# Three edits to the weight sums in the first stage of a decoder layer

### What does this kernel compute?

```python
def _act_quant(x):
    scale = QB / jnp.clip(jnp.max(jnp.abs(x), axis=-1, keepdims=True), 1e-05, None)
    q = jnp.clip(jnp.round(x * scale), -QB - 1, QB) / scale
    return x + jax.lax.stop_gradient(q - x)
def _weight_quant(w):
    scale = 1.0 / jnp.clip(jnp.mean(jnp.abs(w)), 1e-05, None)
    q = jnp.clip(jnp.round(w * scale), -1.0, 1.0) / scale
    return w + jax.lax.stop_gradient(q - w)
def _bitlinear(x, w):
    return jnp.einsum('...i,oi->...o', _act_quant(x), _weight_quant(w))
...
normed = _layernorm(hidden_states, ln_w, ln_b)
q = _bitlinear(normed, Wq)     # 1024 x 1024
k = _bitlinear(normed, Wk)     # 256 x 1024
v = _bitlinear(normed, Wv)     # 256 x 1024
# then rope on q and k, attention, _bitlinear(out, Wo), cross-attention, experts
```

### Which lines change?

Wk's two rows are lifted by the step (added, not taken off again) on GpSimd instead of rounded on VectorE; the step is taken off as the bias of ScalarE's sum of absolute values, one sum for each row. Wv is multiplied by its scale on ScalarE instead of GpSimd. Wq's total on TensorE is cut in two calls, and there are fewer filling matmuls. On VectorE, `largest(1)` stands behind Wk's step, and `turn_keys(1)` ahead of Wq's scale.

```diff
-WARM_FIRST, WARM_KEYS, WARM_REST, WARM_OUT = 5, 12, 18, 10
+WARM_FIRST, WARM_KEYS, WARM_REST, WARM_OUT = 5, 8, 8, 10
...
-            def total_q():
-                pe.wait_ge(scaled[WK], 1)
+            def total_q(first, last):
                 num = SUMS_ACT + 2
-                for i in range(num):
+                for i in range(first, last):
...
-            pe.wait_ge(summed_k, 1)
-            total(TOTAL_K, [wsum[:, 1:2]])
+            pe.wait_ge(summed_k, ROWS_K)
+            total(TOTAL_K, [wsum[:, 1 + j:2 + j] for j in range(ROWS_K)])
             transpose_act(1)
             fill(WARM_KEYS)
...
             transpose_act(2)
             fill(WARM_REST)
-            total_q()
+            pe.wait_ge(scaled[WK], 1)
+            total_q(0, SUMS_ACT)
+            total_q(SUMS_ACT, SUMS_ACT + 2)
             transpose_act(3)
...
-            act.wait_ge(nat_k_round, ROWS_K)
             act.wait_ge(summed_v, 1)
-            add_pair(nat_k[:], wsum[:, 1:2]).then_inc(summed_k, 1)
+            for j in range(ROWS_K):
+                act.wait_ge(lifted_k, j + 1)
+                act.activation(junk[:, j], nat_k[:, j, :], ACT.Abs, bias=fall_k[:, j:j + 1], accum_out=wsum[:, 1 + j:2 + j]).then_inc(summed_k, 1)
+            act.wait_ge(scaled[WV], 1)
+            act.activation(as_integers(Wt[:, :, KV:2 * KV]), raw_v[:], ACT.Copy, scale=wr[:, WV:WV + 1]).then_inc(rounded[WV], 1)
             lay_act(0)
...
+            def lift_keys(j):
+                pool.wait_ge(stepped_k, 1)
+                lift_row(pool, nat_k[:, j, :], step_k[:, j:j + 1]).then_inc(lifted_k, 1)
...
             refine_factors(1)
+            pool.wait_ge(nat_k_in, 16)
+            pool.wait_ge(guessed_k, 1)
+            for j in range(ROWS_K):
+                lift_keys(j)
             to_integers(0)
             to_integers(1)
-            pool.wait_ge(raw_v_in, 16)
-            divide(WV, raw_v[:], Wt[:, :, KV:2 * KV])
...
             largest(0)
-            largest(1)
...
-            round_keys(0)
+            dve.tensor_scalar(fall_k[:], step_k[:], -1.0, None, ALU.mult).then_inc(stepped_k, 1)
+            largest(1)
             token_scales(0)
-            round_keys(1)
...
             values_low(1)
+            turn_keys(1)
             scale_of(WQ, TOTAL_Q, D * D)
-            turn_keys(1)
```

More of the change, by code:

```diff
@@ L184, in project @@
         junk = sb("junk", [P, 2, D], BF16)
-        wsum = sb("wsum", [P, 2], F32)
+        wsum = sb("wsum", [P, 1 + ROWS_K], F32)
         wpart = sb("wpart", [P, SUMS_ACT + 2], F32)
@@ L189, in project @@
         step_k = sb("step_k", [P, ROWS_K], F32)
+        fall_k = sb("fall_k", [P, ROWS_K], F32)
         y_all = sb("y", [P, NT, D], F32)
@@ L231, in project @@
         q_full = sem("q_full")
-        guessed_k, guessed_o, nat_k_round = sem("guessed_k"), sem("guessed_o"), sem("nat_k_round")
+        guessed_k, guessed_o, stepped_k, lifted_k = sem("guessed_k"), sem("guessed_o"), sem("stepped_k"), sem("lifted_k")
         summed_last = sem("summed_last")
@@ L316, in total_q @@
                     mm = pe.matmul(psW[:, TOTAL_Q:TOTAL_Q + 1], ones[:], wpart[:, i:i + 1], start=(i == 0), stop=(i == num - 1))
-                mm.then_inc(totalled, 1)
+                if last == num:
+                    mm.then_inc(totalled, 1)
             def fill(num):
@@ L432, in sum_wq @@
                 else:
-                    act.wait_ge(summed_k, 1)
+                    act.wait_ge(summed_k, ROWS_K)
                 num = (chunks.stop - chunks.start) * D
@@ L605, in token_scales @@
                 ch.link(dve.tensor_scalar(sx[:, own], am[:, own], SHRINK, None, ALU.mult))
-            def round_keys(j):
-                round_row(dve, nat_k[:, j, :], step_k[:, j:j + 1]).then_inc(nat_k_round, 1)
             def scale_of(n, use, size):
```

### What did one profiled run look like?

The page is one execution under the profiler, slowest core; times in us unless marked ns, Lnnn a source line. Parts: engine busy times, 40 slices in busy tenths (PEclk is TensorE's granted clock), DMA queues, the critical chain, the costliest instruction groups (busy, mean ns, idle before and its releaser), DMA issues.

```text
span 246.7 us, 5545 instructions; the slowest of 8 cores (241.4 to 246.7 us)
## 1 busy us (share of the span) xinstructions
PE 213.0 (86%) x2184; PEld 138.8 (56%) x2184; DVE 192.5 (78%) x387; ACT 150.2 (61%) x243; POOL 138.6 (56%) x186
## 2 busy tenths in 40 slices
PE   5504999999759879999999988699989999999983
PEld 2103757343433446767676657448989885665551
DVE  0799968999677668999988899687977545585864
ACT  2153988663666989979887978754456554233120
POOL 0073735555899899455667687233889839003130
PEclk9999999999995877999999999999999999999999
DMA  6899999500789520334243059691000000000004
GB/s 151 302 317 331 316 319 319 193 0 0 191 208 305 154 88 5 89 97 164 85 127 113 25 137 320 234 288 49 1 3 3 3 0 0 3 0 4 0 0 171
DMA packets 11613, 31.56 MB, mean 128 GB/s; under 512 B 4162, under 2 KB 4546, under 8 KB 10948
## 3 DMA queue, kind: packets, MB, share of 16 engines
q1 hardware_dynamic: 11008, 31.07, 40.6%
q10 hardware_dynamic: 580, 0.14, 0.3%
HBM read 30.14 MB, written 1.05 MB: 126 GB/s over the span
## 4 chain that ended last, share of the span: by engine, by line
PE 44%; DVE 15%; ACT 7%; issue 3%; DMA 3%; SPq 1%; DVEq 0%; ACTq 0%
PE a_psO L1194 10%; PE a_psM L1194 5%; DVE a_lo L1693 4%; PE a_psM L1102 4%; PE a_psS L1130 3%; DMA a_mk<-mask 3%; PE a_psM L1220 3%; ACT a_pt L1440 2%; PE a_psC L1194 2%; ACT a_junk L1451 2%; DVE a_nm L1689 2%; PE a_psO L108 1%; PE a_psS L1265 1%; DVE a_pt L1741 1%; PE a_psO L1147 1%
## 5 line engine op out<-in xcount | busy, mean ns | idle before, releaser
L1623 POOL TENSOR_TENSOR a_lo<-a_pt 128x512 f16<-128x512 f32 x40 | 44.0, 1120 | 18.4 <-ACT a_pt L1440 17.9
L1689 DVE TENSOR_REDUCE a_nm<-a_psM 128x1 f16<-128x512 f32 x60 | 39.9, 688 | 9.3 <-PE a_psM L1102 8.8
L1440 ACT ACTIVATE a_pt<-a_psS 128x512 f32<-128x512 f32 x64 | 36.9, 591 | 10.9 <-PE a_psS L1130 10.4
L1102 PE MATMUL a_psM<-a_st 96*128 96x512 f16 x60 | 24.4, 418 | 3.9 <-DVE a_nm L1689 3.3
L1130 PE MATMUL a_psS<-a_st 97*128 97x512 f16 x64 | 25.8, 403 | 2.2 <-ACT a_pt L1440 1.4
L1147 PE MATMUL a_psO<-heads,a_lo 128*128 128x33 f16 x256 | 25.4, 178 | 1.7 <-issue 1.7
L1145 PE MATMUL a_psO<-heads,a_pt 128*128 128x33 f16 x256 | 25.7, 179 | 0.3 <-DVE xt L1701 0.3
L1145 PEld LDWEIGHTS a_psO<-heads,a_pt 128*128 128x128 bf16 x256 | 22.1, 98 | 7.0 <-issue 2.4
L1146 PE MATMUL a_psO<-heads,a_pt 128*128 128x32 f16 x256 | 25.4, 178 | 0.0
L1146 PEld LDWEIGHTS a_psO<-heads,a_pt 128*128 128x128 bf16 x256 | 21.0, 98 | 4.3 <-issue 0.5
L1147 PEld LDWEIGHTS a_psO<-heads,a_lo 128*128 128x128 f16 x256 | 20.7, 96 | 0.0
(11 more groups left out here) (303 smaller groups left out, 658.9 us busy)
## 6 DMA issues: line engine op xcount, KB each, us to landing
p_raw_q<-wqT SPq DMA_DIRECT2D x8, 512.0 KB, 23.2
a_raw<-woT SPq DMA_DIRECT2D x8, 512.0 KB, 3.6
xt<-x SPq DMA_DIRECT2D x4, 512.0 KB, 8.9
Wo<-wo_nat SPq DMA_DIRECT2D x4, 512.0 KB, 21.7
a_raw<-wq SPq DMA_DIRECT2D x4, 512.0 KB, 5.5
a_pt<-wout SPq DMA_DIRECT2D x4, 512.0 KB, 8.0
a_raw<-wout SPq DMA_DIRECT2D x3, 512.0 KB, 11.4
p_nat_k<-wk_nat SPq DMA_DIRECT2D x1, 1024.0 KB, 12.8
```

Of the source, the lines that this page charges most:

```text
L1102: pe.matmul(bank[:], st[0:96, g % ST_RING, 1 + pr, t * P:(t + 1) * P], st[0:96, g % ST_RING, 0, :], start=True, stop=True).then_inc(m_full, 1)
L1440: act.activation(pt[:, h % 3, c, :], psS[step % 2][:], ACT.Exp).then_inc(s_free, 1)
L1623: ins = pool.tensor_tensor(lo[:, h % 3, c, :], pt[:, h % 3, c, :], pt_hi[h % 3][:, c, :], ALU.subtract)
L1689: dve.tensor_reduce(nm[:, g % 2, t, pr:pr + 1], bank_of(w)[0][:], AX.X, ALU.max, negate=True).then_inc(m_free, 1)
```

### What were the times without the change?

| | before |
|---|---|
| median of 3 runs | 248.88 us (248.46 to 249.2) |
| the profiled execution, its time | 249.22 us |
| its span on the slowest core | 246.7 us |
| spans of the 8 cores | 241.4 to 246.7 us |
| mean granted clock of the cores | 0.965 to 1.000 |
| PE, DVE, ACT, POOL busy | 86%, 78%, 61%, 56% of the span |

### What happened to the run time?

Faster: a run takes 0.61% less time than it did.

The changed kernel takes 247.47 us (246.28 to 249.19, 15 runs) beside 248.97 us (248.33 to 250.67, 15 runs) of the kernel before: ratio 0.9939, 95% interval 0.992 to 0.9958. That is 1.5 us, or 0.6%, faster. The forecast was 248.4 us in a range of 246.9 to 250.0.

The account below looks back on a forecast made before the run. Wq's arrival bounds the first stage up to about 36.5 us, then VectorE to its end. VectorE losing its idle 0.39 us takes 0.4 us off 248.88, giving 248.5; predicted 248.4 us, between 246.9 and 250.0.

Parts of the forecast that it names:

- The one term of the sum: First stage, VectorE ahead of Wq's scale: a key tile turned first removes its idle 0.39 us, 0.4 us off 248.88.
- Wk's scale 0.3 us sooner: First stage: Wk's rows ready some 2 us sooner, but TensorE totals them behind the first transposes; scale perhaps 0.3 us sooner.
- With four sums totalled ahead: Wq's total on TensorE: only four matmuls left after the last sum, about 0.5 us; total near 37.9 us instead of 38.84.
- The way to slower, fewer fills: TensorE speeding up later, past the 16 projection matmuls, doubles these from 3.6 us; time near 250.5 us; slower overall 0.20.

### Why the prediction held, and what it missed

The change cut TensorE's filling matmuls from 12 and 18 to 8 and 8, moved Wk's rounding to GpSimd and ScalarE and Wv's scaling to ScalarE, cut the call that totals Wq in two, and on VectorE put a key turn ahead of Wq's scale. The kernel went from 248.97 to 247.47 us (ratio 0.9939, 0.992 to 0.9958). The forecast was 248.4 us, from a sum of 0.4 us gained in the first stage (which gives 248.5; the last 0.1 us has no term). The measured time lies in its range of 246.9 to 250.0 us, but the gain is over twice the forecast one, and most of it came by a way that the prediction doesn't name. That the number fell in the range is in part luck. The prediction thought a change within 0.3% the likeliest (0.45) and a faster kernel the next (0.35).

- **Main cause, missed.** Most of the gain comes from a shorter TensorE program. With 14 one-column matmuls put into an idle stretch of TensorE, which bring the number of instructions back and 0.5 us of TensorE's time where it waits anyway, the changed kernel went from 247.07 to 248.56 us, beside 249.06 us of the kernel before on the same chip. The other way round, the kernel before with its fills made half as many and twice as wide gained 0.35% (ratio 0.9965, 0.9933 to 0.9998) with nothing else changed.
- **Where that shows.** 0.5 to 0.7 us of it lie outside the spans of the cores: the time less the longest span is 2.3 to 2.5 us in the mean in every kernel with the old number of matmuls (1.8 to 3.0 us in single executions), and 1.8 us in every shorter one (1.76 to 1.87). The traces of the longer ones have, on most cores, an 18th load of 16 KB of TensorE's instructions, which starts 1.1 to 2.1 us behind the core's last instruction; the shorter ones have 17, the last one some 16 us ahead of the end. The rest lies in the spans: the mean core's span grew by 0.7 us with the 14 matmuls (243.30 to 243.99 us) and shrank by 0.65 us with the wide fills (245.23 to 244.58 us).
- **The one term of the sum, 0.4 us off: near the size, for another reason.** The prediction took VectorE's idle 0.39 us ahead of Wq's scale as what the key turn would fill. From ScalarE's last sum of Wq to the second stage's first load the mean core took 24.46 us before and 24.14 us after (24.17 us in a second trace), 0.3 us less; from the landing of Wq's last piece it was 25.6 and 25.4 us. The key turn is not what brings this: with the turn ahead of the scale but the old fills it was 24.39 us, and with fewer fills and the turn behind the scale 23.87 us, where VectorE had no wait on 7 of 8 cores (all from one execution each). That latter kernel took 247.13 us. What removes the wait is TensorE being ready sooner. The changed kernel padded back to the old length took 0.9987 and 0.9978 of the kernel before in two measurements, 0.3 to 0.6 us, with intervals that reach 1.0.
- **Wk's scale 0.3 us sooner: as forecast.** It came at 26.95 us before and 26.62 us after, on the mean core. On core 1 its sums were ready 1.5 us before TensorE got to them.
- **"With four sums totalled ahead": near in time, wrong in reason.** The two calls change nothing; the cut alone took 249.19 beside 249.03 us. TensorE reaches the sums in time because 10 of the 18 fills ahead of them are gone. The total ended 1.46 us behind the last sum before, and 0.66 us after (core 1); about 0.5 us was forecast. Over the 8 cores it was 0.8 to 2.5 us before, 0.7 to 0.9 us after, and 0.8 to 2.4 us in the changed kernel with the old fills. The scale itself came 0.2 us later on the mean core (39.41 and 39.63 us), where 0.5 us was forecast.
- **The way to slower, fewer fills: it happens, and cost less than forecast.** Fewer fills alone left the projections of Wk and Wv at mostly half rate on three of eight cores (5.4 to 6.0 us for 16 matmuls, not 3.6) and Wq's scale late there. That kernel was put near 250.5 us for this case and took 248.49 us. It ate the gain of the other five in the first stage, but these three were not the slow cores (spans of 241.8, 241.3 and 242.9 us, the longest being 247.5), so it doesn't explain why that kernel's longest span stayed (246.61 us, before 246.55). In the changed kernel the next 16 projections took 4.3 to 5.3 us on all cores, not 3.6 to 3.7. The three cores with 4.9 to 5.3 us had a granted clock of 0.5 during part of that stretch; no core of the kernels with the old fills' time, narrow or wide, had one there. It did not lengthen the stage: from Wq's scale, which comes ahead of them, to the first load all 8 cores took 22.00 to 22.02 us.

Two things stay open. The first is why the program's length moves the spans as well. In the traces the first load comes at 61.35 us in the changed kernel and at 61.43 us with the 14 matmuls, so what they lengthen lies in the second stage. The mean granted clock went from 0.986 to 0.983, which at 244 us is 1.4 us more at half rate. Over all the runs a core's span is 1.7 us longer for each 0.01 less of mean granted clock, so by that estimate 0.5 of the 0.7 us go with the clock; what ties the program's length to it was not tried. That the 14 matmuls act by their place, in a stretch where TensorE stood idle, was not tried either, but it can't be the reason in the kernel with the wide fills, which has nothing there and shows the same size. The longest spans say less than the mean ones: 1.1 us more with the 14 matmuls, 0.45 us less with the wide fills. The second is how the rest divides: fewer fills and the moved work bring more together than each alone (ratios 0.9974 and 1.0002 alone), and the fills' time in fewer instructions cost the changed kernel 1.1 us, with intervals of about 0.3% on each ratio.

### What carries over to other kernels?

Compare the time less the longest span before and after a change, not just the spans: a few instructions more or less on the longest engine can take a whole load of instructions in or out at the end, for 0.5 to 0.7 us here, and an edit that seems to be about something else gets the credit. Filling matmuls cost instructions too, so use few wide ones rather than many narrow ones. And when two edits aim at the same wait, such as fewer fills and another order on VectorE, measure them one by one; here the second had nothing left to fill: the kernel took 247.13 us without it and 247.47 and 247.07 us with it.

### What did the runs show of the hardware?

- TensorE's instructions arrive in loads of 16 KB (the queue "instruction: 1, 0.02" above), 17 or 18 in this program's traces, each taking 0.9 to 2.6 us. That they are TensorE's is seen from the last one, which comes and goes with 14 matmuls. The Trainium skill, "Runtime: NRT & Kernel Launch", section "Instruction fetch mechanics", says that an engine's instructions are refilled in 16 KiB blocks of 256 instructions and that crossing a boundary is mostly hidden. The trace agrees on the size. For a load that falls behind the last output the measurement differs: the kernels that have it take 0.5 to 0.7 us more outside the spans.
- The same matmuls can take 1.7 times as long while the granted clock in the records is 1.00: in the kernel before, the fills at 28.04 us took 198 ns each, and those at 35.47 us took 118 ns, both in a stretch granted at 1.00. The later drop is in the records, at 0.57 in the mean from 40 to 44 us on core 1 of the changed kernel:

```profile
core 1: us, PE busy (x) PEld busy (x) DVE busy (x) ACT busy (x) POOL busy (x), PEclk, DMA share, GB/s
36.00:40.00 4.00, 2.57 (x22) 2.30 (x20) 3.00 (x8) 3.82 (x10) 0.00 (x0) 1.00 1.04 313
40.00:44.00 4.00, 4.00 (x15) 1.78 (x14) 3.93 (x8) 2.12 (x3) 3.27 (x3) 0.57 0.98 304
44.00:48.00 4.00, 4.00 (x21) 1.78 (x19) 4.00 (x10) 3.70 (x5) 2.73 (x3) 1.00 0.83 311
```

- A ScalarE sum over 1024 elements with the bias taken from a tile took 1.13 to 1.15 us on core 1 of the changed kernel, against 1.04 us there for a sum of Wq over as many elements without one.
